# Experts of 128-row blocks turned into blocks of two 64-row pieces

### Which function is being tuned?

```python
B, S, H, I, E, K = (..., 256, 128, 64, 8)
logits = jnp.einsum('bsh,he->bse', hidden_states.astype(jnp.float32), router_w)
affinity = jax.nn.sigmoid(logits)
top_scores, top_idx = jax.lax.top_k(affinity, K)
top_w = top_scores / (jnp.sum(top_scores, axis=-1, keepdims=True) + 1e-09)
router_mask = jnp.einsum('bske,bsk->bse', one_hot, top_w)
shared = jnp.einsum('bsi,ih->bsh', jax.nn.silu(hidden_states @ shared_gate_w) * (hidden_states @ shared_up_w), shared_down_w)
gate_out = jnp.einsum('bsh,ehi->bsei', hidden_states, expert_gate_k)
up_out = jnp.einsum('bsh,ehi->bsei', hidden_states, expert_up_k)
expert_act = jax.nn.silu(gate_out) * up_out
routed = jnp.einsum('bsei,eih->bsh', expert_act * router_mask[..., None], expert_down_k)
return shared + routed
```

### What was edited?

The experts' rows are padded to pieces of 64 rows, and a block is two pieces, which may belong to two experts: (14336/64 + 64)/2 = 144 blocks. Each product of a block becomes two, one for each half of the block's rows, with 64 stationary columns and writing 64 of the 128 PSUM partitions. The upper piece's weights are read from the ring; the lower piece's are first copied to a buffer of their own (eight of them), gate and up (512 columns) by ScalarE and down (256) by VectorE, each of which now reads the expert's number of the block from a table into a register. All engines go by pairs of blocks. On ScalarE a pair is: copy, silu, copy, silu, two output copies, two stores. Ids of a block are gathered in two halves (four indirect DMAs in all instead of two). The table-building code follows; its changes of size and of PSUM columns are left out here, as are semaphores shared by the two layers.

```diff
 
-    def __init__(self, n, experts, topk, ring, wsize):
-        self.n, self.E, self.K, self.R, self.wsize = n, experts, topk, ring, wsize
-        self.NBLK = -(-(TOK * topk // P + experts) // 4) * 4
+    def __init__(self, n, experts, topk, ring, wsize, piece):
+        self.n, self.E, self.K, self.R, self.wsize, self.piece = n, experts, topk, ring, wsize, piece
+        self.NBLK = -(-(TOK * topk // piece + experts) * piece // P // 4) * 4
+        self.NP = self.NBLK * P // piece
+        self.CAP = TOK // piece
...
         before = sb("before", [P, P])
         upto = sb("upto", [64, 64])
...
-        xT0 = W[:, 16128:16640].rearrange("p (u c t) -> p u c t", u=2, c=DC)
+        xT0 = W[:, 16128:17152].rearrange("p (u c t) -> p u c t", u=4, c=DC)
         ysb0 = W[:, 21504:22528].rearrange("p (u d) -> p u d", u=4)
         sg = mlp[:, 1024:1280].rearrange("p (u i) -> p u i", u=2)
         shw = W[:, 14336:15104]
+        lower = [W[:, 17152 + 768 * i:17920 + 768 * i] for i in range(5)]
+        lower += [flat[:, 512 + 768 * i:1280 + 768 * i] for i in range(3)]
...
+            rows0 = table[0].rearrange("(n p) o -> n (p o)", p=half)
             for i, n in enumerate((P, L0E.NBLK - P)):
-                nc.gpsimd.indirect_dma_start(
-                    out=idrow0[0:n, i, :], out_offset=None, in_=rows0,
-                    in_offset=bass.IndirectOffsetOnAxis(ap=gcol[0:n, i:i + 1], axis=0)).then_inc(S0.idrow_in, 16)
+                for k in range(2):
+                    nc.gpsimd.indirect_dma_start(
+                        out=idrow0[0:n, i, half * k:half * k + half], out_offset=None, in_=rows0,
+                        in_offset=bass.IndirectOffsetOnAxis(ap=gcol[0:n, 2 * i + k:2 * i + k + 1],
+                                                            axis=0)).then_inc(S0.idrow_in, 16)
 
             def gathers1(l, s):
 
...
-                    return W[:, bass.ds(RING + (rank % l.R) * l.wsize + 256 * c, 256)]
-
-                def step(turn, i, lo, hi=0):
-
-                    j = At(turn, i, UNROLL)
+                half = l.piece
+                first = [pe.alloc_register(f"upper_rank{i}") for i in range(4)]
+                slots = [pe.alloc_register(f"ring_slot{i}") for i in range(UNROLL)]
+
+                def weights(c, i, k):
+
+                    if k:
+                        return lower[i % UNROLL][:, 256 * c:256 * c + 256]
+                    slot = pe.snap(slots[i % UNROLL], min_val=0, max_val=(l.R - 1) * l.wsize)
+                    return W[:, bass.ds(RING + slot + 256 * c, 256)]
+
+                def load_upper(j, i):
+
+                    pe.reg_load(loaded_rank, brow[0:1, bass.ds(2 * j, 1)])
+                    pe.reg_alu(first[i % 4], loaded_rank, 0, ALU.max)
+                    pe.reg_alu(slots[i % UNROLL], first[i % 4], l.R - 1, ALU.bitwise_and)
+                    pe.reg_alu(slots[i % UNROLL], slots[i % UNROLL], l.wsize, ALU.mult)
+
+                def pair(turn, i, lo, hi=0):
+
                     if hi < 1:
-                        pe.wait_ge(s.xg_in[j.m], 16 * (j.turn + 1))
-                        for c in range(DC):
-                            mm = nc.tensor.transpose(psG[:, j.m2, c * P:(c + 1) * P], xg0[:, j.m, c * P:(c + 1) * P],
-                                                     ident[:])
-                        mm.then_inc(s.xT_full, 1)
-                    j = At(turn, i - 1, UNROLL)
+                        if lo >= 1:
+                            pe.wait_ge(s.xT_done, At(turn, i, UNROLL).j)
+                        for k in range(i, i + 2):
+                            j = At(turn, k, UNROLL)
+                            pe.wait_ge(s.xg_in[j.m], 16 * (j.turn + 1))
+                            for c in range(DC):
+                                mm = nc.tensor.transpose(psG[:, j.m2, c * P:(c + 1) * P], xg0[:, j.m, c * P:(c + 1) * P],
+                                                         ident[:])
+                            mm.then_inc(s.xT_full, 1)
+                    if lo >= 2:
+                        for k in range(i - 4, i - 2):
+                            j = At(turn, k, UNROLL)
+                            pe.wait_ge(s.h_done, j.j + 1)
+                            nc.tensor.transpose(psT[:, j.m2, 0:P], hh[:, j.m2, :], ident[:]).then_inc(s.hT_full, 1)
                     if lo >= 1 and hi < 2:
-                        rank = rank_at(i - 1, l)
-                        pe.wait_ge(s.xT_done, j.j + 1)
-                        pe.wait_ge(s.loaded, rank + 1)
-                        for c in range(DC):
-                            mm = nc.tensor.matmul(psG[:, 2 + j.m2, 0:256], xT0[:, j.m2, c, :], weights(c, rank),
-                                                  start=(c == 0), stop=(c == DC - 1))
-                        mm.then_inc(s.gu_full, 1)
-                    j = At(turn, i - 2, UNROLL)
-                    if lo >= 2 and hi < 3:
-                        pe.wait_ge(s.h_done, j.j + 1)
-                        nc.tensor.transpose(psT[:, j.m2, 0:P], hh[:, j.m2, :], ident[:]).then_inc(s.hT_full, 1)
-                    j = At(turn, i - 3, UNROLL)
-                    if lo >= 3:
-                        pe.wait_ge(s.hT_done, j.j + 1)
-                        if not (isinstance(j.j, int) and j.j < 2):
-                            pe.wait_ge(s.y_done, j.j - 1)
-                        nc.tensor.matmul(psO[:, j.m2, 0:D], hhT[:, j.m2, :], weights(2, rank_at(i - 3, l)), start=True,
-                                         stop=True).then_inc(s.y_full, 1)
+                        for k in range(i - 2, i):
+                            j = At(turn, k, UNROLL)
+                            pe.wait_ge(s.xT_done, j.j + 1)
+                            pe.wait_ge(s.loaded, pe.snap(first[k % 4], min_val=0, max_val=l.E - 1) + 1)
+                            pe.wait_ge(s.up_copied, j.j + 1)
+                            for c in range(DC):
+                                for h in range(2):
+                                    mm = nc.tensor.matmul(psG[half * h:half * h + half, 2 + j.m2, 0:256],
+                                                          xT0[:, j.m, c, half * h:half * h + half], weights(c, k, h),
+                                                          start=(c == 0), stop=(c == DC - 1))
+                            mm.then_inc(s.gu_full, 1)
+                    if lo >= 2:
+                        for k in range(i - 4, i - 2):
+                            j = At(turn, k, UNROLL)
+                            pe.wait_ge(s.hT_done, j.j + 1)
+                            pe.wait_ge(s.down_copied, j.j + 1)
+                            if not (isinstance(j.j, int) and j.j < 2):
+                                pe.wait_ge(s.y_done, j.j - 1)
+                            for h in range(2):
+                                mm = nc.tensor.matmul(psO[half * h:half * h + half, j.m2, 0:D],
+                                                      hhT[:, j.m2, half * h:half * h + half], weights(2, k, h),
+                                                      start=True, stop=True)
+                            mm.then_inc(s.y_full, 1)
                     if hi < 1:
-                        load_rank(At(turn, i, UNROLL).j, i, l)
-
-                for i in range(UNROLL):
-                    step(0, i, i)
+                        for k in range(i, i + 2):
+                            load_upper(At(turn, k, UNROLL).j, k)
+
+                for i in range(0, UNROLL, 2):
+                    pair(0, i, i // 2)
                 with pe.Fori(1, l.NBLK // UNROLL) as turn:
-                    for i in range(UNROLL):
-                        step(turn, i, 3)
-                for i in range(3):
-                    step(l.NBLK // UNROLL, i, 3, i + 1)
+                    for i in range(0, UNROLL, 2):
+                        pair(turn, i, 2)
+                for i in range(0, 4, 2):
+                    pair(l.NBLK // UNROLL, i, 2, i // 2 + 1)
 
             def blocks1(l, s):
                 pe.wait_ge(s.tables, 1)
...
 
-                def step(turn, i, lo, hi=0):
-                    j = At(turn, i - 1)
-                    if lo >= 1 and hi < 2:
-                        act.wait_ge(s.gu_full, j.j + 1)
-                        nc.scalar.activation(sg[:, j.m2, :], psG[:, 2 + j.m2, 0:P], ACT.Silu).then_inc(s.sg_done, 1)
-                    j = At(turn, i - 3)
-                    if lo >= 3:
-                        act.wait_ge(s.y_full, j.j + 2)
-                        act.wait_ge(s.y_stored[j.m], 16 * j.turn + 16)
-                        nc.scalar.activation(ysb0[:, j.m, :], psO[:, j.m2, 0:D], ACT.Copy).then_inc(s.y_done, 1)
-                        act.wait_ge(s.y_done, j.j + 1)
-                        store(l, s, j)
-
-                for i in range(4):
-                    step(0, i, i)
-                with act.Fori(1, l.NBLK // 4) as turn:
-                    for i in range(4):
-                        step(turn, i, 4)
-                for i in range(3):
```

(196 more changed lines are left out.)

50 lines of the change are left out of this document (21 added, 29 removed).

### What does the profiler show before the change?

The page is one execution under the profiler, slowest core; times in us unless marked ns, Lnnn a source line. Parts: engine busy times, 40 slices in busy tenths (PEclk is TensorE's granted clock), DMA queues, the critical chain, the costliest instruction groups (busy, mean ns, idle before and its releaser), DMA issues. The chain is left out here.

```text
span 3050.0 us, 58232 instructions
## 1 busy us (share of the span) xinstructions
PE 2865.1 (94%) x17235; PEld 1974.4 (65%) x17236; DVE 1521.8 (50%) x4447; ACT 1027.7 (34%) x2683; POOL 913.9 (30%) x1721
## 2 busy tenths in 40 slices
PE   7999999999999999999699997999999999999798
PEld 5766667677666767666588874555565556565466
DVE  4444555444555444455455545555555455544343
ACT  1333333233333333333144332333433344333221
POOL 1012211111212121121255534444344444340332
PEclk9999999999999999999799998999999999999899
DMA  6000000000000000000488892001000100000350
GB/s 216 9 6 8 8 8 8 8 2 6 8 8 8 8 3 5 8 8 4 145 254 257 248 158 80 26 21 37 23 20 20 35 25 20 20 23 4 106 190 22
DMA packets 93839, 158.20 MB, mean 52 GB/s; under 512 B 23362, under 2 KB 68431, under 8 KB 92240
## 3 DMA queue, kind: packets, MB, share of 16 engines
q1 hardware_dynamic: 44304, 89.04, 9.0%
q0 software_dynamic: 22320, 45.30, 6.4%
q10 hardware_dynamic: 27152, 23.09, 2.2%
HBM read 124.58 MB, written 33.71 MB: 52 GB/s over the span
## 5 line engine op out<-in xcount | busy, mean ns | idle before, releaser
L1549 ACT ACTIVATE probs<-psG,nmax 112x375 f32<-112x375 f32 (+1 forms) x512 | 316.9, 620 | 317.3 <-DVE nmax L1921 282.4
L941 PE MATMUL psG<-W,ctxT 128*125 128x512 f32 (+2 forms) x896 | 408.5, 599 | 4.0 <-DVE v L2485 4.0
L935 PE MATMUL psG<-ctxT,W 128*128 128x375 f32 (+1 forms) x1024 | 389.7, 528 | 7.8 <-ACT ctxT L1732 6.5
L1921 DVE TENSOR_REDUCE nmax<-psG 112x1 f32<-112x375 f32 (+1 forms) x512 | 287.2, 602 | 210.9 <-PE psG L883 116.5
L929 PE MATMUL psG<-hT,W 128*128 128x112 f32 x2304 | 315.9, 295 | 42.8 <-issue 39.2
L929 PEld LDWEIGHTS psG<-hT,W 128*128 128x128 f32 x2304 | 298.3, 208 | 72.7 <-issue 51.1
L900 PEld LDWEIGHTS psT<-ident,probs 112*125 112x125 f32 (+2 forms) x1792 | 211.3, 174 | 170.6 <-ACT probs L1549 100.6
L935 PEld LDWEIGHTS psG<-ctxT,W 128*128 128x128 f32 x1024 | 190.0, 190 | 170.7 <-issue 108.6
L900 PE MATMUL psT<-ident,probs 112*125 112x112 f32 (+2 forms) x1792 | 261.0, 285 | 29.6 <-ACT probs L1549 15.8
L941 PEld LDWEIGHTS psG<-W,ctxT 128*125 128x125 f32 (+2 forms) x896 | 159.6, 187 | 177.8 <-issue 170.8
L883 PE MATMUL psG<-kT,qT 64*112 64x375 f32 (+1 forms) x1024 | 251.7, 563 | 1.1 <-DVE v L2485 0.6
(11 more groups left out here) (377 smaller groups left out, 4145.3 us busy)
## 6 DMA issues: line engine op xcount, KB each, us to landing
W<-in_ew SPq DMA_DIRECT2D x64, 384.0 KB
expert_rows<-W ACTq DMA_DIRECT2D x176, 128.0 KB
W<-in_ew SPq DMA_DIRECT2D x8, 2048.0 KB
ctxT<-in_ctxT SPq DMA_DIRECT2D x16, 375.0 KB, 3.2
kT<-in_ctx SPq DMA_DIRECT2D x16, 375.0 KB
W<-in_eb SPq DMA_DIRECT2D x8, 640.0 KB
normed_rows<-hrow SPq DMA_DIRECT2D x32, 112.0 KB, 1.9
W<-normed_rows,ids POOLq DMA_INDIRECT x176
```

What stands on the lines that cost most here:

```text
L935: mm = nc.tensor.matmul(bank[:, 0:n], wt[:, c, n0 + j * P:n0 + (j + 1) * P], src[:, c, 0:n], start=(c == 0), stop=(c == DC - 1))
L941: mm = nc.tensor.matmul(bank[0:kn, 0:512], src[:, c, k0:k0 + kn], wt[:, c, n0 + half * 512:n0 + (half + 1) * 512], start=(c == 0), stop=(c ...
L1549: nc.scalar.activation(probs[:, 2 * (s % 2) + i, 0:keys], psG[0:T, score_banks(s)[i], 0:keys], ACT.Exp, bias=nmax[:, h:h + 1], accum_out=r ...
L1921: nc.vector.tensor_reduce(nmax[:, 2 * s + i:2 * s + i + 1], psG[0:T, score_banks(s)[i], 0:keys], AXX, ALU.max, negate=True).then_inc(max_r ...
```

### How long did it take before?

| | |
|---|---|
| median of three runs | 3053.32 us |
| profiled execution: its time, its span | 3052.11 us, 3050.0 us |
| busy over the span: TensorE (PE) | 2865.1 us, 94% |
| VectorE (DVE), ScalarE (ACT), GpSimd (POOL) | 1521.8, 1027.7, 913.9 us |
| first and last start of a block's turning matmul (line 1281, 176 blocks) | 1517.2 and 1816.3 us |
| busy of 1600 to 1700 us: PE, DVE, ACT | 100.00, 55.83, 40.08 us |

### Did it help?

The kernel needs nearly the same time, 0.26% more.

The changed kernel takes 3060.35 us (median of 13 runs, 3053.94 to 3064.93), and the kernel before, measured beside it, 3051.24 us. The ratio is 1.0026, with a 95% interval of 1.0018 to 1.0035: slower by a quarter of a per cent, where some 20 us less was forecast.

What follows compares the result with a forecast made beforehand. ScalarE was taken to bound the experts' stage at about 1.9 us a block: 144 x 1.9 = 274 us, plus 4 us pipeline, against 302 us before, 24 us less. With 3 us more ahead: 3032 us, range 3004 to 3075 us.

Steps and rivals of the forecast that it cites:

- TensorE is the bound before, and 32 blocks are 53 us: Stage of the 64 experts: TensorE always busy at 1.65 us a block, so 32 blocks fewer would be 53 us.
- Halved products overlap; a block is 1.65 to 1.8 us on TensorE: TensorE in the experts' stage: the two halves of a product overlap imperfectly, putting a block at 1.65 to 1.8 us.
- What the change adds falls on ScalarE, and ScalarE becomes the bound: Experts' stage: ScalarE's copy, silu, output copy and store are 1.65 us, with register work and waiting about 1.9 us a block.
- The sum: ScalarE's work a block: copy 0.65, silu 0.28, output copy 0.38, store issue 0.34 us, plus register read and wait.
- The 0.15 to 0.5 us a block for register work: ScalarE, each block: estimate for reading the number into a register and waiting for the output copy before its store.
- The way to the other side: ScalarE's register reads and waits don't hide: 2.3 us a block, stage 331 us, kernel 3085 us; chance of slower 0.20.
- DMA doesn't bind: Experts' stage: data moved falls with the blocks, so DMA, at a share of 0.85 before, is not the bound.
- 3 us more ahead of the stage, 4 us for a longer pipeline: Two more id gathers and larger tables ahead cost about 3 us; filling and emptying a longer pipeline some 4 us.

### Why was the prediction wrong?

The forecast was 3032 us, some 20 us less; the kernel became 9 us slower, ratio 1.0026 (1.0018 to 1.0035).

**The main cause.** The change takes 32 of 176 blocks away and makes each of the other 144 slower, 2.13 instead of 1.71 us, which uses up the gain. What the prediction missed is the reading of the lower pieces' experts into registers on VectorE: two reads, 1.04 us in every pair of blocks, between its last gated product and its first copy of turned rows. With VectorE's reads alone taken out, and both weight copies left at full size, the stage of the experts fell from 304.9 to 284.1 us and the kernel to 0.9939 of the one before (0.9922 to 0.9955): it would have been a gain, some 19 us by the ratio, about what was forecast.

The slower blocks cost some 60 us together (304.9 us against the 244.7 us of 144 blocks at the old pace). Of these 20.8 us are VectorE's reads, 10.2 us ScalarE's reads once VectorE's are gone, 3.2 us the copies. The other 26.0 us are left with neither reads nor copies on these two engines; they belong to TensorE, its halved products (an undisturbed pair of blocks takes 3.54 us, and two undisturbed blocks before took 3.26 us) and its own reads.

**Why so short a thing costs so much.** VectorE is busy only half the time, but it stands in the middle of the pipeline: TensorE can't do the down products before VectorE has copied the turned gated product, and that copy is queued behind the reads and the copy of turned rows. In the changed kernel's trace TensorE's down products at 1603.26 us start after a wait of 0.26 us for that copy. TensorE's own two reads, which stand at the end of a pair, then show as a further hole of 0.86 us ahead of the next turning products. Before the change TensorE read just as many numbers, one a block at 0.30 us, and was busy 100 of 100 us, so there they were covered. That they no longer are because its queue has run empty is argued from this, not shown by itself. With TensorE's reads moved ahead of its down products the stage was 10.1 us shorter, so both sets of reads lie in one loop; moving them didn't hide them, as 20.1 us of holes ahead of the down products between 1600 and 1700 us show. Why pairs of about 3.5 us alternate with pairs of up to 4.9 us wasn't worked out further.

**Step by step.**

- *TensorE is the bound before, and 32 blocks are 53 us.* Right: it was busy 100 of 100 us between 1600 and 1700 us. By first and last turning product a block had 1.71 us over the whole stage.
- *Halved products overlap; a block is 1.65 to 1.8 us on TensorE.* The overlap is there: with neither reads nor copies the 16 gate and up records of a pair, of 256 columns each, take 1.78 us from the first of them to the next product (1608.92 to 1610.70), 0.111 us a record. In the kernel before four full-width records take 0.87 us, counted the same way, 0.217 us a record:

```profile
1601.53 1.03 PE L1290 MATMUL psG<-W 128*128 x4
1602.40 0.27 PE L1296 MATMUL psT<-ident,mlp 128*128 128x128 f32 x1
```

The size holds too where nothing disturbs a pair, at its upper end: 3.54 us a pair, 1.77 us a block. The average was 1.89 us, mostly for a reason that the step left out, TensorE's own reads. Between the start of a pair's down products and the next turning products, where they stand, it took 0.96 to 1.82 us, 1.15 us on average; with the reads moved away from there it took 1.01 to 1.02 us in all 66 pairs read. Of the least time, 0.96 us, eight records at half an old down record's 0.215 us (0.43 us for two) would be 0.86 us; and from the two turned gated products to the first halved product it is 0.31 us, where two such records came to 0.22 us before. The Trainium skill, page "TensorEngine Tiling (Array Packing)", Key Properties, says that a change of the tiling mode, not just of the tile, drains TensorE. A pair changes the mode twice, between the full-width turning products and the 64-column ones, and the trace's 0.1 us at each of those two places agree with it; no run took the changes of mode away, so this part is argued. Even so, 1.89 us a block alone left a ratio of 0.9932, so it isn't what made the kernel slower.

- *What the change adds falls on ScalarE, and ScalarE becomes the bound.* This is the step that failed. With ScalarE's reads alone taken out the stage stayed at 304.7 us, and ScalarE waited 21.0 us for TensorE between 1600 and 1700 us instead of 3.3. With copies of 8 columns instead of 512 and 256 the stage stayed at 304.0 us, though ScalarE was busy 34 us of 100 instead of 52. The sum added up ScalarE's work, since that was the largest, and left VectorE out since its work was small. The 0.15 to 0.5 us a block for register work was near in size, 0.5 us measured, but it was booked to the wrong engine, and only once: VectorE's reads stood in the sum at nothing, and measured 20.8 us of the stage.
- *ScalarE's part is not zero, but it is second.* Without VectorE's reads the stage was 284.1 us; with ScalarE's taken out too it was 273.9 us. Taking the copies away as well gave 270.7 us. So 20.8, 10.2 and 3.2 us, in this order; taken out first, ScalarE's reads gave 0.2 us. The 3.2 us are not shown to be more than chance, since the kernel with neither reads but both copies has a ratio of 0.9931, and the one without the copies too 0.9932.
- *The way to the other side: 2.3 us a block and 3085 us, if ScalarE's register reads and waits don't hide.* Near in kind, wrong in place: the reads that don't hide and matter are VectorE's and TensorE's. At 2.13 us a block the kernel came some way towards it. By the prediction's own terms this case is 3089 us, as its 3085 us leave out the 4 us of filling and emptying, and both lie above the stated range.
- *DMA doesn't bind.* Right: its share fell from 0.85 to 0.71, and TensorE waited 3.9 us for gathered rows in the whole stage, 10.0 us before.
- *3 us more ahead of the stage, 4 us for a longer pipeline.* The stage began 2.3 us earlier in spite of four gathers of ids instead of two, but this start lay anywhere from 1514.0 to 1524.4 us in kernels with the same code ahead of it, so it says nothing on the 3 us. Emptying alone took 4.7 us more.

**What stays open.** In the three runs without ScalarE's reads (ScalarE's alone out, both engines' out, both engines' and the copies out) the stage began 8.6 to 9.4 us later (1523.6 to 1524.4 us instead of 1515.0), though nothing ahead of it was changed in them. Some 7 us of this are there 90 us ahead of the stage: GpSimd's last copy of line 621, which stands in the loop over tiles of tokens, starts at 1435.0 to 1435.5 us in these three and at 1428.2 us in the changed kernel. That is why the run without ScalarE's reads has a ratio of 1.0046 at an unchanged stage, and why the ratios of the run without VectorE's reads (0.9939) and of the one without either's (0.9931) lie closer than their stages. No run was made to find the cause; for what the reads cost, the stage lengths are the firmer measure.

### What carries over to other kernels?

Reading a number from SBUF into a register, with the register operations behind it, took about half a microsecond of the sequencer here. It cost nothing on TensorE while TensorE was busy without a break, and its full 1.04 us a pair on VectorE, which had just finished all it had; so count it as work of every engine that reads, at the place where it stands. When work is added to several engines, don't ask only which has the largest sum: ask which stands between two products of the bounding engine. There a hole of 1 us a pair cost 20.8 us, while 18 of ScalarE's 52 busy us in 100 could go and the stage was 0.9 us shorter. A trace in which all engines show holes side by side doesn't name the one that matters; taking them out one engine at a time did.

### What did the runs show of the hardware that wasn't expected?

- The load of one number from SBUF into a register (TENSOR_LOAD) takes 0.28 us on ScalarE's sequencer and 0.30 us on VectorE's and TensorE's, and with the register operations behind it 0.5 us. The Trainium skill, page "Runtime: NRT & Kernel Launch", section "Instruction fetch mechanics", gives about 200 ns a register for such loads from HBM, as round trips; the loads here are from SBUF and measured longer; no run here loads from HBM.
- 64-column products of 256 columns in alternate halves overlap almost fully: 0.111 us a record against 0.217 us at full width.
- ScalarE's copy of 128x512 within SBUF takes 0.63 us, and 34% less of ScalarE's busy time in the stretch looked at (51.81 to 33.98 us) changed the stage by 0.9 us.
